# Two pairs of expert tiles per step, and the group reads of the second expert layer in pieces on another queue

**Profiler page.** How to read it: one execution, slowest core, us unless ns; L and a number is a source line. 1 busy time by engine, 2 the same in 40 slices (tenths; PEclk the granted TensorE clock), 3 DMA queues, 4 the chain that set the end, 5 groups by cost and what they waited for, 6 DMA issues and landing times. The chain is left out here.

```text
span 1516.6 us, 27674 instructions
## 1 busy us (share of the span) xinstructions
PE 1253.0 (83%) x7917; PEld 816.7 (54%) x7971; DVE 909.6 (60%) x2890; ACT 712.3 (47%) x1370; POOL 856.1 (56%) x1056
## 2 busy tenths in 40 slices
PE   5999993999996268988898898599996699886756
PEld 2565653777774144545454554356664576664633
DVE  5778761222222579999999995477776243364426
ACT  1111111666664068888898888111110465554430
POOL 1575654444443777777767641066766477766550
PEclk9999997999998589999999999799999799998888
DMA  9992324899895311111111000223333598989864
GB/s 369 395 384 104 120 89 137 265 298 296 279 298 189 100 50 36 43 42 45 38 38 45 28 0 1 111 93 111 118 110 113 177 278 264 298 279 321 269 226 153
DMA packets 111315, 250.52 MB, mean 165 GB/s; under 512 B 22800, under 2 KB 56208, under 8 KB 109840
## 3 DMA queue, kind: packets, MB, share of 16 engines
q0 software_dynamic: 43008, 127.71, 24.6%
q1 hardware_dynamic: 64208, 119.05, 23.6%
q10 hardware_dynamic: 4032, 2.98, 0.6%
HBM read 134.58 MB, written 115.08 MB: 165 GB/s over the span
## 5 line engine op out<-in xcount | busy, mean ns | idle before, releaser
L253 POOL DMA_INDIRECT sorted_x<-r_xn,rows x256 | 257.7, 1007 | 191.4 <-DVE rows L353 106.5
L767 POOL DMA_INDIRECT results<-e_y,e_dest x192 | 186.9, 974 | 106.1 <-ACT e_y L851 54.5
L865 DVE TENSOR_TENSOR e_h<-e_sg,e_p_u 128x128 f32<-128x128 f32 x192 | 55.3, 288 | 314.0 <-ACT e_sg L840 307.5
L807 PE MATMUL e_p_u<-up,e_xT 128*128 x1536 | 213.7, 284 | 8.2 <-ACT e_hT L845 7.3
L807 PEld LDWEIGHTS e_p_u<-up,e_xT 128*128 128x128 f32 x1536 | 193.2, 198 | 14.2 <-issue 13.7
L799 PE MATMUL e_p_x<-ident,e_xt 128*128 128x128 f32 x768 | 130.4, 295 | 83.0 <-DMA e_xt<-sorted_x 78.9
L1292 DVE TENSOR_REDUCE a_mx<-a_p_s 128x2 f32<-128x512 f32 x256 | 172.5, 683 | 14.7 <-PE a_p_s L1547 13.0
L851 ACT ACTIVATE e_y<-e_p_y 128x512 f32<-128x512 f32 x192 | 114.6, 597 | 119.5 <-PE e_p_y L821 68.8
L492 ACT ACTIVATE r_hT<-r_p_g 128x512 f32<-128x512 f32 x60 | 35.8, 597 | 274.9 <-PE r_p_u L524 274.9
L799 PEld LDWEIGHTS e_p_x<-ident,e_xt 128*128 128x128 f32 x768 | 84.1, 145 | 147.9 <-DMA e_xt<-sorted_x 86.2
L836 ACT ACTIVATE e_xT<-e_p_x 128x512 f32<-128x512 f32 x192 | 114.5, 596 | 91.5 <-PE e_p_x L799 90.8
(11 more groups left out here) (209 smaller groups left out, 2304.2 us busy)
## 6 DMA issues: line engine op xcount, KB each, us to landing
sorted_x<-r_scratch SPq DMA_DIRECT2D x48, 528.0 KB, 16.3
e_xt<-sorted_x POOLq DMA_DIRECT2D x96, 264.0 KB, 4.2
e_xt<-sorted_x SPq DMA_DIRECT2D x96, 264.0 KB
e_dn<-in_dn SPq DMA_DIRECT2D x384, 64.0 KB, 3.2
results<-e_y POOLq DMA_DIRECT2D x96, 256.0 KB, 3.5
yk<-results SPq DMA_DIRECT2D x8, 2048.0 KB, 11.8
up<-in_up SPq DMA_DIRECT2D x2, 4096.0 KB, 20.9
up<-in_up SPq DMA_DIRECT2D x8, 1024.0 KB, 5.2
```

The source lines that it names most:

```text
L253: pool.indirect_dma_start(io.sorted_x[:, :], bass.IndirectOffsetOnAxis(ap=st.rows[:, k, t:t + 1], axis=0), xn[:, t, :], None).then_inc(sca ...
L767: pool.indirect_dma_start(io.results[:, :], bass.IndirectOffsetOnAxis(ap=dest[:, i:i + 1], axis=0), y[p % 4][:, j, :], None).then_inc(y_ou ...
L807: last = nc.tensor.matmul(p_u[c2][:, j * P:(j + 1) * P], xT[c2][:, j, c, :], st.up[:, ds(at[j] + c * 2 * F, 2 * F)], start=(c == 0), stop= ...
```

**Timings so far.**

| | before |
|---|---|
| median of 3 runs | 1527.08 us (1526.37 to 1528.35) |
| profiled execution | 1518.38 us |
| its span on the core | 1516.6 us |
| mean granted TensorE clock | 0.938 |
| busy share PE / DVE / ACT / POOL | 83% / 60% / 47% / 56% |

**Computes.**

```python
def _L0_ffn_ref(x, router_w, router_bias, wg, wu, wd, swg, swu, swd):
    ...
    comb = jnp.zeros((n, E), dtype=flat.dtype).at[jnp.arange(n)[:, None], topk_idx].set(topk_scores)
    g = jax.nn.silu(jnp.einsum('nd,edf->nef', flat, wg))
    u = jnp.einsum('nd,edf->nef', flat, wu)
    routed = jnp.einsum('ne,nef,efd->nd', comb, g * u, wd)
    ...
    return (routed + shared).reshape(b, t, d)

x = x + 0.5 * _L0_ffn_ref(_layernorm(x, axis=-1), ...)
x = x + _L0_attn_ref(_layernorm(x, axis=-1), ...)
x = x + 0.5 * _L0_ffn_ref(_layernorm(x, axis=-1), ...)
```

**Modification.** Each engine takes two pairs per step, `s` and `s+1`, in one order: rows, first product, hidden transpose of one pair, the same three of the next, then both second products (TensorE) or both result copies (ScalarE). `hT` gets four buffers in place of two. In the second layer the group read moves from SyncE's queue to ScalarE's, in four pieces of 128 tokens (512 KB), one behind each step; a semaphore for each half of a group lets VectorE begin with half of it, and it adds half by half. The row destinations wait for the loaded tile and no longer for its transpose. `combine_and_store` reads its two groups in such pieces too, still on SyncE's queue. The functions of a stage are otherwise what they were.

```diff
-        hT = [m.sb(n + f"hT{i}", [P, P]) for i in range(2)]
+        hT = [m.sb(n + f"hT{i}", [P, P]) for i in range(4)]
...
             def load_x(s):
                 if s >= 4:
                     sp.wait_ge(dest_ready, s - 4 + 1)
+                    sp.wait_ge(xT_done, s - 4 + 3)
                 sp.dma_start(xt[s % 4][:, :, :], src[:, s, :, :]).then_inc(x_in[s % 4], 16)
...
-            def take_results(g):
-                for q in range(4):
-                    sp.wait_ge(y_out[q], (bounds[g] // 8) * 32)
-                wait(sp, summed, GT * K * (g - 1))
-                sp.dma_start(st.yk[g % 2][:, :, :, :], io.token_results[g * GT:(g + 1) * GT, :, :]
-                             .rearrange("o p (k d) -> p o k d", k=K)).then_inc(got[g % 2], 16)
...
-                    g = (p - bounds[0] // 2 - 10) // 8
+                    g = (p - bounds[0] // 2 - 10) // 8 - 2
                     if (p - bounds[0] // 2 - 10) % 8 == 0 and g >= 0:
-                        if g >= 2:
-                            store_sums(g - 2)
-                        take_results(g)
+                        store_sums(g)
                 store_sums(EARLY - 1)
...
+            def down(p, q):
+                b = q % 2
+                pe.wait_ge(hT_copied, p + 3)
+                pe.wait_ge(dn_in[q], (p - q) * 8 + 32)
+                wait(pe, y_ready, p - 1)
+                for j in range(2):
+                    last = nc.tensor.matmul(p_y[b][:, j, 0:D], hT[q][j * F:(j + 1) * F, :], dn[q][j * F:(j + 1) * F, :],
+                                            start=True, stop=True)
+                last.then_inc(down_done, 1)
+
+            def two(s, q):
+
+                for a in range(2):
+                    if real(s + a - 1):
+                        _, at = nc.values_load_multi_w_load_instructions(
+                            st.where_up[0:1, ds(2 * (s + a - 1), 2)], engines=(mybir.EngineType.PE,), min_val=0,
+                            max_val=(E - 1) * KC * 2 * F, skip_runtime_bounds_check_because=held)
+                    if real(s + a):
+                        rows(s + a, q + a)
+                    if real(s + a - 1):
+                        up(s + a - 1, (1 + a) % 2, at)
+                    if real(s + a - 2):
+                        hidden(s + a - 2, a)
+                for a in range(2):
+                    if real(s + a - 3):
+                        down(s + a - 3, (q + a + 1) % 4)
+
...
+            def take_results(g, j):
+                for q in range(4):
+                    act.wait_ge(y_out[q], (bounds[g] // 8) * 32)
+                wait(act, summed, GT * K * (g - 1))
+                act.dma_start(st.yk[g % 2][:, j, :, :], io.token_results[g * GT + j, :, :].rearrange("p (k d) -> p k d", k=K))\
+                    .then_inc(got[g % 2][j // 2], 16)
+
+            def two(s, q):
+                keep_rows(s, 0)
+                silu(s - 1, 1)
+                keep_hidden(s - 2, (q + 2) % 4)
+                keep_rows(s + 1, 1)
+                silu(s, 0)
+                keep_hidden(s - 1, (q + 3) % 4)
+                keep_results(s - 3, (q + 1) % 4)
+                keep_results(s - 2, (q + 2) % 4)
+
+            if scatters:
+                first = bounds[0] // 2 + 6
+                lead = first % 8
+                for s in range(0, lead, 2):
+                    two(s, s % 4)
+                with act.Fori(0, first // 8) as i:
+                    for q in range(0, 8, 2):
+                        two(8 * i + lead + q, (lead + q) % 4)
+                for s in range(first, NPAIR + 4, 2):
+                    two(s, s % 4)
+                    g, j = (s - first) // 8, (s - first) % 8 // 2
+                    if g < NG - 2:
+                        take_results(g, j)
+            else:
+                steps(act, two)
...
+                    b = q % 2
+                    v.wait_ge(x_in[q], (s - q) * 4 + 16)
...
+            def two(s, q):
+                keep_hidden(s - 2, (q + 2) % 4)
+                gate(s - 1, 1)
+                destinations(s, q)
+                keep_hidden(s - 1, (q + 3) % 4)
+                gate(s, 0)
+                destinations(s + 1, q + 1)
+
             def add_results(g, i):
 
-                if i == 0:
-                    v.wait_ge(got[g % 2], (g // 2 + 1) * 16)
-                for a in (2 * i, 2 * i + 1):
-                    k, t = a // GT, g * GT + a % GT
+                h, k = i // 4, i % 4
+                if k == 0:
+                    v.wait_ge(got[g % 2][h], (g // 2 + 1) * 32)
+                for t in (g * GT + 2 * h, g * GT + 2 * h + 1):
                     if k:
-                        v.wait_ge(summed, GT * K * g + a - GT + 1)
+                        v.wait_ge(summed, GT * K * g + 2 * K * h + 2 * (k - 1) + t % 2 + 1)
                     x2 = X[:, t * D:(t + 1) * D]
-                    nc.vector.scalar_tensor_tensor(x2, st.yk[g % 2][:, a % GT, k, :], st.comb_t(t, k), x2,
+                    nc.vector.scalar_tensor_tensor(x2, st.yk[g % 2][:, t % GT, k, :], st.comb_t(t, k), x2,
                                                    ALU.mult, ALU.add).then_inc(summed, 1)
 
             if scatters:
-                first = bounds[0] // 2 + 14
+                first = bounds[0] // 2 + 12
                 lead = first % 8
...
+                for s in range(first, NPAIR + 4, 2):
+                    g, i = (s - first) // 8, (s - first) % 8
                     if g < EARLY:
-                        add_results(g, q)
-                    stage(s, s % 4, [True] * 3)
-                stage(NPAIR, NPAIR % 4, [False, True, True])
+                        add_results(g, i)
+                        add_results(g, i + 1)
+                    two(s, s % 4)
...
@@ -934,9 +983,11 @@
         @block.sync
         def _(sp):
             def take(g):
-                sp.wait_ge(summed, GT * K * (g - 1))
-                sp.dma_start(st.yk[g % 2][:, :, :, :], io.token_results[g * GT:(g + 1) * GT, :, :]
-                             .rearrange("o p (k d) -> p o k d", k=K)).then_inc(got[g % 2], 16)
+                for h in range(2):
+                    sp.wait_ge(summed, GT * K * (g - 2) + 2 * K * (h + 1))
+                    for j in (2 * h, 2 * h + 1):
+                        sp.dma_start(st.yk[g % 2][:, j, :, :], io.token_results[g * GT + j, :, :]
+                                     .rearrange("p (k d) -> p k d", k=K)).then_inc(got[g % 2][h], 16)
 
             take(EARLY + 1)
```

More of the change, by code:

```diff
@@ L683, in experts, with real, steps @@
         bounds = [E + GT * K * (g + 1) for g in range(NG)]
[L685 to L694, removed]
+        def real(p):
+            return not isinstance(p, int) or 0 <= p < NPAIR
+        def steps(eng, two):
+            for s in range(0, 8, 2):
+                two(s, s % 4)
+            with eng.Fori(0, (NPAIR - 8) // 8) as i:
+                for q in range(0, 8, 2):
+                    two(8 * i + 8 + q, q % 4)
+            for s in range(NPAIR, NPAIR + 4, 2):
+                two(s, s % 4)
         @block.sync
@@ L787, in _, with rows @@
             pe.sem_inc(hT_done, 2)
-            def stage(s, q, live):
+            def rows(s, q):
                 b = q % 2
[L791 to L823, removed]
@@ L825, in _, with up @@
-            steps(pe, stage, 3)
+                pe.wait_ge(x_in[q], (s - q) * 4 + 16)
+                for j in range(2):
+                    for c in range(KC):
+                        last = nc.tensor.transpose(p_x[b][:, j, c, :], xt[q][:, j, c * P:(c + 1) * P], st.ident[:, :])
+                last.then_inc(xT_done, 1)
+            def up(p, b, at):
+                pe.wait_ge(xT_copied, p + 3)
+                wait(pe, hT_copied, p + 1)
+                for j in range(2):
+                    for c in range(KC):
+                        last = nc.tensor.matmul(p_u[b][:, j * P:(j + 1) * P], xT[b][:, j, c, :],
+                                                st.up[:, ds(at[j] + c * 2 * F, 2 * F)],
+                                                start=(c == 0), stop=(c == KC - 1), skip_group_check=True)
+                last.then_inc(up_done, 1)
@@ new lines, in hidden @@
+            def hidden(p, b):
+                pe.wait_ge(h_done, p + 3)
+                nc.tensor.transpose(p_h[b], h[b][:, :, :].rearrange("p j f -> p (j f)"), st.ident[:, :]).then_inc(hT_done, 1)
+            def down(p, q):
[3 more added lines that the diff above has]
+                wait(pe, y_ready, p - 1)
+                for j in range(2):
+                    last = nc.tensor.matmul(p_y[b][:, j, 0:D], hT[q][j * F:(j + 1) * F, :], dn[q][j * F:(j + 1) * F, :],
+                                            start=True, stop=True)
+                last.then_inc(down_done, 1)
@@ L827, in _ @@
+            steps(pe, two)
         @block.scalar
@@ L830, in _, with keep_rows, silu @@
             act.sem_inc(silu_done, 2)
-            def stage(s, q, live):
-                b = q % 2
-                if live[0]:
```

(95 more changed lines are left out.)

**After the run.** Run time went up by 1.2%.

The changed kernel takes 1543.88 us (1542.13 to 1546.05, 4 runs) against 1526.72 us (1521.52 to 1528.35, 4 runs): ratio 1.0119, 95% interval 1.0091 to 1.0147. It is 17 us slower. The profiled execution's span is 1540.3 us, 23.7 us more than before, at a mean granted clock of 0.943 (0.938 before). The spans differ by more than the medians as the profiled execution of the kernel before was a quick one: 1518.38 us, 8 us under its median, where that of the changed kernel took 1542.13 us, 2 us under its median.

The account below looks back on a forecast made before the run. The prediction took DMA traffic to bound the second expert layer's gain at 26 us. It took 20 us there and 2 us in the first layer: 1527 - 20 - 2 = 1505 us, 8 times in 10 between 1492 and 1521.

Parts of the forecast that it names:

- the paired order in the first layer: First expert layer: fewer changes between kinds of product for TensorE, more slack for ScalarE and VectorE; 2 us gained.
- the paired order in the second layer: Second expert layer: two pairs per step were allowed no gain, as that layer is not at TensorE's pace.
- what held up the second layer: Second expert layer: tile loads stand behind 2 MB reads in SyncE's queue; seven stops of TensorE, 33.8 us together.
- what that is worth: Second expert layer: group reads in 512 KB pieces on another queue give back some 20 us.
- a bound of 26 us from the bytes: Second layer's stretch with group reads: 41.5 MB in 145 us need 119 us at 348 GB/s, so 26 us at most.
- The end behind the last write: End of the kernel: last groups' reads start slightly earlier, but VectorE's adds bound it; under 1 us gained.
- the bound by GpSimd's pace: Second layer's stretch with group reads: 89 writes at 1.25 us need 111 us, so at most about 33 us come back.
- My strongest way to the other side: Second layer: ScalarE's pieces delay results; 3.4 us a pair over 45 pairs, 6 us slower, 1533 us; chance of slower 0.07.

**Why the prediction was wrong.**

The prediction was 1505 us, faster; measured were 1543.88 us, 17 us slower than before. The main cause: with two pairs per step the tile loads are issued too late for TensorE. In the first expert layer GpSimd issues each load behind a store of results, and both results of a step now come at its end; the first load of a step then has 3.5 us until its tile is needed and takes 4.6 us. With only GpSimd's order changed, both loads of a step ahead of both stores, the kernel fell from 1543.88 to 1511.13 us, and the first layer's stores from 246.3 to 213.6 us, their span before. In the unpaired kernel, loads issued one pair later alone raised the time from 1525.15 to 1558.94 us.

- **The step that failed: the paired order in the first layer.** I said that it gives TensorE fewer changes between kinds of product and the other engines more slack, and allowed a gain of 2 us. It costs 32 us: with the old code in that layer alone the kernel took 0.9908 of the kernel before (1511.28 us) and not 1.0119. I had looked at what each engine does in a step and had not followed the loads. One pair fewer, about 2.2 us, lies between a load's issue and its use, and the kernel before had just 1 us of margin there (5.2 us for a load of 4.2 us), although its TensorE waited only 3.3 us for tiles in 240 us.
- **TensorE saves nothing.** Once the loads are in time, a step takes 4.49 us, twice the 2.24 us of one pair.
- **Also missed: the paired order in the second layer.** I put it at nothing, as that layer is not at TensorE's pace. It costs 15.6 us: with the new reads in both cases, and the old order in the first layer, the kernel took 1511.28 us with the paired order in the second layer and 1495.66 us with the old one. More than half of it is late loads again, here behind SyncE's wait for the second products: issuing the tile loads ahead of that wait brought the kernel with early loads in the first layer from 0.9913 to 0.9847 of the kernel before, about 10 us, and the span of the second layer's writes from 266.4 to 255.7 us, with 247.8 us in the old order. The cause of the rest stays open.
- **Right: what held up the second layer.** I said that tile loads stood behind reads of 2 MB on SyncE's queue, seen in seven stops of TensorE of up to 6.9 us. Five of them make up nearly all of the wait, 6.4 to 6.9 us each, and each ends some 14 us behind the issue of a read of 2 MB. The trace of the kernel before shows one such load, issued 1.8 us behind a read, waited for until 11.8 us after its issue, while its queue was at the read. With the old order, the reads in 512 KB pieces on ScalarE's queue and half groups in the adds, the kernel took 1495.66 us against 1525.15 us, and TensorE's longest wait for a tile was 2.2 us. How much of this the queue brings and how much the pieces was not measured.
- **Too small: what that is worth.** I took 20 us, under a bound of 26 us from the bytes and the 348 GB/s of one 20 us stretch. It was 29.5 us. With the reads alone the last 92 of the 192 writes, those beside the reads, took 121.4 us in place of 148.5, which is 27 us. The rate was no ceiling: this kernel moved 363 GB/s over 100 us. And nothing of the bound was lost by reads, loads and scatters meeting all the time, for which I had taken off 6 us. The end behind the last write, where I expected under 1 us, was 2.2 us shorter. (145 - 111 us, the bound by GpSimd's pace, are 34 and not 33 us, which changed nothing.)
- **My strongest way to the other side was another one.** It was that reads on ScalarE's queue hold up loads and scatters until a pair takes 3.4 us. In the stretch with reads the changed kernel made 89 writes in 132 us, 3.0 us for a pair where it was 3.26 us; the reads are the part that gains.

The reads brought 29.5 us (1525.15 to 1495.66), the paired order in the second layer took back 15.6 us (to 1511.28) and in the first layer 32.6 us more (to 1543.88). These are steps of one chain of runs, so that they add up is no check; the check is that the loads' order alone gave back 32.8 us in the first layer.

The Trainium skill bears on the reads. Its page "DMA: Bandwidth & Descriptors", section "Issuing engines are not separate DMA queues", says that DMAs from the scalar, sync and gpsimd engines run on the same 16 DMA engines, and that spreading them only saves sequencer time. The traces agree that the rate at a full DMA share is nearly the same, 348 GB/s before, 356 in the changed kernel and 363 with the reads alone; the reads on the other queue and in pieces gained 29.5 us all the same, and TensorE's waits for tiles beside them fell. The page's section "Queues, rings and completion order" says that a DMA engine takes turns between its queues packet by packet. The traces fit this: a tile load on the same queue as a 2 MB read took 11.8 us, and with reads and tile loads on two queues TensorE's longest wait for a tile in the stretch with reads fell from 6.9 to 2.2 us; but the reads were cut to a quarter at the same time.

**What to carry to other kernels.**

Before grouping work into larger steps, list for each load what it stands behind in its queue's program order, and count the time from that event to the first use against the load's time to landing; an engine that is busy throughout tells nothing of how thin that margin is (TensorE was busy for 176 of 180 us here, with 1 us of margin). When results move to the end of a step, move the loads out from behind them: a load needs its buffer free, not the results stored. And look for long transfers that stand ahead of short ones in one queue: here the long read went to another queue and into pieces of a quarter at once, which gained 29.5 us, and which of the two did it was not measured.

**What was not expected of the hardware.**

The same 264 KB tile load took 5.0 us to landing at the median with loads and stores issued in twos between 270 and 480 us, and 4.2 us in the old order between 270 and 450 us, although the DMA engines moved less: 249 against 291 GB/s. With the loads issued early but still in twos it took 4.8 us over the layer, with 290 GB/s from 270 to 450 us, and in the unpaired kernel with late loads, at 242 GB/s, 3.9 us. So a load issued in twos takes longer at the same mean rate, and the mean rate alone says little of how long a load will take.
